# Granules from two parts of the batches, aligned to the end of an expert's rows, with 17 granule turns written into the last steps of attention

### Which function is being tuned?

```python
x = x + attn0(layernorm(x))      # 16 heads, causal softmax, output projection
x = x + moe0(layernorm(x))       # 8 experts, top 2: relu(x @ W1[e] + b1[e]) @ W2[e] + b2[e]
x = x + attn1(layernorm(x))
x = x + moe1(layernorm(x))       # 8 experts, top 2: (silu(x @ w0[e]) * (x @ w1[e])) @ wo[e]
# a token's two expert outputs are weighted by a softmax over its two gates and added
```

### What was edited?

The 32 batches are cut into two parts, the first 26 and the last 6. Each has its own count and its own table of granules (59 and 19 turns, 78 in all, for 72 before). A granule is laid so that the last one of an expert in a part ends at the expert's last row of that part; the first one then begins up to 255 rows early, in rows of the part before (computed twice, with equal results) or in 256 spare rows that lie ahead of every expert and are written once, at the start of the kernel. The fills behind an expert's rows are gone. The table of the first part is worked out by DVE in steps 1 and 2 of attention's drain, that of the second in step 6. The first 17 granule turns are written into the slots of drain steps 3 to 7 (`TURN_AT`); the loads for them wait for the first part's table and rows alone. The loads of turn 17 and later wait for all rows and the second table. Layer 1's preparation of the up weights moves to drain steps 2 and 3. Token numbers change so that one partition's rows of `back_dram` are contiguous in DRAM (`(p n) d` for `(n p) d`). The layer 0 output bias moves to the space of the raw up weights, so the raw up weights of layer 1 are loaded once all granules of layer 0 are through.

The diff, cut to its core:

```diff
-GRANULES = 72
+EARLY = 26
+GRANULES_A = ((EARLY * 512 + 8 * 255) // GRANULE)
+GRANULES_B = (((32 - EARLY) * 512 + 8 * 255) // GRANULE)
+GRANULES = GRANULES_A + GRANULES_B
 UNROLL = 12
-STRIDE = TOKENS + GRANULE
+STRIDE = GRANULE + TOKENS
 ROW = D + 2
 SPILL = EXPERTS * STRIDE
+TURN_AT = ({(3, 4): 0, (3, 8): 1, (4, 1): 2, (4, 4): 3, (4, 7): 4, (4, 10): 5, (5, 1): 6, (5, 4): 7, (5, 7): 8, (5, 10): 9,
+            (6, 1): 10, (6, 4): 11, (6, 7): 12, (6, 10): 13, (7, 3): 14, (7, 7): 15, (7, 10): 16},
+           {(3, 5): 0, (3, 9): 1, (4, 5): 2, (4, 9): 3, (5, 5): 4, (5, 8): 5, (5, 11): 6, (6, 1): 7, (6, 3): 8, (6, 5): 9,
+            (6, 7): 10, (6, 9): 11, (6, 11): 12, (7, 2): 13, (7, 5): 14, (7, 8): 15, (7, 11): 16})
+LAST_STATIC = 17
...
-def pipeline(eng, count, deepest, slots, work, also=None, unroll=RING):
+def pipeline(eng, count, deepest, slots, work, also=None, unroll=RING, done=0):
...
-    for i in range(first):
+    for i in range(done, first):
...
+        turns = TURN_AT[layer]
+
         def with_attention(i, slot):
-            if i == count + 3 + layer and slot < EXPERTS:
-                prepare(0, slot)
+            step = i - count - layer
+            if step == 2 and slot >= 9:
+                for k in range(3 * (slot - 9), min(3 * (slot - 8), EXPERTS)):
+                    prepare(0, k)
+            if layer and step == 3 and slot >= 8:
+                for k in range(2 * (slot - 8), 2 * (slot - 7)):
+                    prepare(1, k)
+            table(step, slot)
+            if (step, slot) in turns:
+                feed_forward(lambda back: Batch(turns[(step, slot)] - back, None, GRANULES, UNROLL), 0)
...
-        table()
-        pipeline(eng, GRANULES, 8, 1, feed_forward, unroll=UNROLL)
+        pipeline(eng, GRANULES, 8, 1, feed_forward, unroll=UNROLL, done=len(turns))
...
-        b_down = x_row[:, :, :, :, :].rearrange("p r s t c -> p (r s t c)")[:, 0:EXPERTS * D]
+        b_down = raw_up[:, :, :].rearrange("p e h -> p (e h)")[:, 0:EXPERTS * D]
...
-        back_view = [back_dram[s * TOKENS:(s + 1) * TOKENS, :].rearrange("(n p) d -> p n d", p=P) for s in range(PICKS)]
+        back_view = [back_dram[s * TOKENS:(s + 1) * TOKENS, :].rearrange("(p n) d -> p n d", p=P) for s in range(PICKS)]
...
-        BU, BH, BX, BY = ((2, 3), (4, 7)), (0, 1), 6, 5
+        BU, BH, BX, BY = ((2, 3), (4, 1)), 0, 6, (1, 7)
...
-        def fill(eng, e):
-
-            at = eng.value_load(starts[0:1, e:e + 1], min_val=0, max_val=SPILL)
-            eng.dma_start(rows_dram[bass.ds(at, GRANULE), :].rearrange("(p t) c -> p t c", t=TILES), spare[:, :, :]).then_inc(filled, 16)
...
+            sp.wait_ge(spare_ok, 1)
+            for k in range(EXPERTS + 1):
+                sp.dma_start(rows_dram[k * STRIDE:k * STRIDE + GRANULE, :].rearrange("(p t) c -> p t c", t=TILES), spare[:, :, :]).then_inc(filled, 16)
...
-                sp.wait_ge(starts_ok, layer + 1)
-                if layer == 0:
-                    sp.wait_ge(spare_ok, 1)
-                    sp.dma_start(rows_dram[SPILL:SPILL + GRANULE, :].rearrange("(p t) c -> p t c", t=TILES), spare[:, :, :]).then_inc(filled, 16)
-                for e in range(EXPERTS // 2):
-                    fill(sp, e)
+                sp.wait_ge(table_ok, 2 * layer + 1)
                 for r in range(RING):
-                    sp.wait_ge(rows_sent[r], 64 * TURNS[r] * (layer + 1))
-                if layer == 0:
-                    sp.dma_start(b_down, w["b2"].rearrange("e d -> (e d)").partition_broadcast(P)).then_inc(b_in, 16)
-                sp.wait_ge(table_ok, layer + 1)
-                sp.wait_ge(filled, 16 * (1 + EXPERTS * (layer + 1)))
+                    sp.wait_ge(rows_sent[r], 64 * (TURNS[r] * layer + (EARLY - r + RING - 1) // RING))
+                sp.wait_ge(filled, 16 * (1 + EXPERTS))
 
                 def granule(at, slot):
                     b = at(0)
                     if b.exists:
                         back = at(UNROLL)
+                        if layer == 0 and b.least == 4:
+                            sp.wait_ge(up_split, EXPERTS)
+                            sp.dma_start(b_down, w["b2"].rearrange("e d -> (e d)").partition_broadcast(P)).then_inc(b_in, 16)
+                        if b.least == LAST_STATIC:
+                            for r in range(RING):
+                                sp.wait_ge(rows_sent[r], 64 * TURNS[r] * (layer + 1))
+                            sp.wait_ge(table_ok, 2 * layer + 2)
...
-                    sp.wait_ge(up_split, EXPERTS)
+                    sp.wait_ge(F["raw_ok"], GRANULES)
...
-                ins = nc.gpsimd.memset(expert_rows[:, :, e:e + 1], float(STRIDE // P * e))
+                ins = nc.gpsimd.memset(expert_rows[:, :, e:e + 1], float(STRIDE // P * e + GRANULE // P))
...
-                        ins = nc.gpsimd.iota(number, pattern=[[TOKENS, PICKS], [P, TILES]], base=0, channel_multiplier=1)
+                        ins = nc.gpsimd.iota(number, pattern=[[TOKENS, PICKS], [1, TILES]], base=0, channel_multiplier=TILES * BATCHES)
                     else:
-                        ins = nc.gpsimd.tensor_scalar(number, x_row[:, (b.ring + RING - 1) % RING, :, :, D + 1].bitcast(I32), SEQ, None, ALU.add)
+                        ins = nc.gpsimd.tensor_scalar(number, x_row[:, (b.ring + RING - 1) % RING, :, :, D + 1].bitcast(I32), TILES, None, ALU.add)
...
-                def table():
-                    act.wait_ge(starts_ok, layer + 1)
-                    act.wait_ge(spare_ok, 1)
-                    for e in range(EXPERTS // 2, EXPERTS):
-                        fill(act, e)
-                    if layer:
-                        for e in range(EXPERTS):
-                            prepare(1, e)
-                    act.wait_ge(table_ok, layer + 1)
...
+                        if b6.least in (EARLY, BATCHES - 1):
+
+                            counted = taken[:, (b6.ring if b6.least == EARLY else (b6.ring + 1) % RING), 0:1, :]
+                            nc.tensor.matmul(ps[:, BA, 0:2 * EXPERTS].rearrange("p (a e) -> p a e", a=2), ones_b[:, :], counted.broadcast_to([P, 2, EXPERTS]), start=True, stop=False, skip_group_check=True)
+                            nc.tensor.matmul(ps[:, BA, EXPERTS:2 * EXPERTS], ones_b[:, :], expert_rows[:, 0, :], start=False, stop=True, skip_group_check=True).then_inc(count_ps, 1)
...
+                    if b0.least == LAST_STATIC:
+                        pe.wait_ge(table_ok, 2 * layer + 2)
                     if b2.exists:
+                        if b2.least == 0:
+                            pe.wait_ge(table_ok, 2 * layer + 1)
+                            pe.wait_ge(S["p_exp"], after_all * UNITS)
+                            pe.wait_ge(S["o_rows_ok"], after_all)
+                            pe.wait_ge(up_split, EXPERTS * (1 + 2 * layer))
...
+                        if b6.least in (EARLY, BATCHES - 1):
+                            part = int(b6.least != EARLY)
+                            dve.wait_ge(count_ps, 2 * layer + part + 1)
+                            after(dve, R["pos_ps"], b6, 1, 1, base)
+                            nc.vector.tensor_copy(ends[:, part, :, :].rearrange("p a e -> p (a e)"), ps[:, BA, 0:2 * EXPERTS]).then_inc(tab, 1)
                         rows_of(b6)
...
-                def table():
...
+                def table(step, slot):
+                    if step == 1 and slot >= 6:
+                        table_part(0, slot - 5)
+                    if step == 2 and slot <= 10:
+                        table_part(0, slot + 7)
+                    if step == 6 and slot <= 8:
+                        table_part(1, 2 * slot + 1)
+                        if slot < 8:
+                            table_part(1, 2 * slot + 2)
+
+                def table_part(part, k):
+
+                    count_e, many_e, need_e, sums_e, upto_e, delta_e, past_j, gone_j, e_j, b_j = table_space(part)
+                    first, span = (0, GRANULES_A) if part == 0 else (GRANULES_A, GRANULES_B)
+                    to = tables[:, :, first:first + span]
+                    dve.wait_ge(tab, TAB * (2 * layer + part) + k)
+                    if k == 1 and part == 0:
+                        ins = nc.vector.tensor_copy(count_e, ends[:, 0, 0, :])
+                    if k == 1 and part == 1:
+                        ins = nc.vector.tensor_tensor(count_e, ends[:, 1, 0, :], ends[:, 0, 0, :], ALU.subtract)
...
+                    if k == 6:
+                        ins = nc.vector.scalar_tensor_tensor(out=start_e[:, 0:EXPERTS], in0=upto_e, scalar=-float(GRANULE), in1=ends[:, part, 1, :], op0=ALU.mult, op1=ALU.add)
...
+                    if k == 12:
+                        ins = nc.vector.scalar_tensor_tensor(out=b_j, in0=j_lane[:, 0:span], scalar=float(GRANULE), in1=b_j, op0=ALU.mult, op1=ALU.add)
+                    if k == 13:
+                        ins = nc.vector.tensor_scalar(to[:, 0, :], b_j, start_e[:, 0:1], float(SPILL), ALU.add, ALU.min)
```

(104 more changed lines are left out.)

38 lines of the change are left out of this document (5 added, 33 removed).

### Where does the old version spend its time?

How to read it: one execution, slowest core, us unless ns; L and a number is a source line. 1 busy time by engine, 2 the same in 40 slices (tenths; PEclk the granted TensorE clock), 3 DMA queues, 4 the chain that set the end, 5 groups by cost and what they waited for, 6 DMA issues and landing times.

```text
span 1671.7 us, 48495 instructions
## 1 busy us (share of the span) xinstructions
PE 1476.5 (88%) x13238; PEld 1226.0 (73%) x13239; DVE 1213.5 (73%) x3717; ACT 1061.2 (63%) x2437; POOL 1143.1 (68%) x1649
## 2 busy tenths in 40 slices
PE   1999999999999839999469999999999975999970
PEld 1688888888888638888347777777777754999970
DVE  5788888888888645555268888888888865555544
ACT  3577777778787716666337777777877763544530
POOL 4347777777777747777535788888888774666660
PEclk9999999999999959999779999999999986999995
DMA  6112222221212033333222232232222213332219
GB/s 186 57 45 68 65 63 68 60 68 58 70 57 70 21 104 93 97 93 96 79 76 71 77 89 85 78 88 79 81 84 79 77 48 94 90 88 84 82 45 298
DMA packets 150456, 138.37 MB, mean 83 GB/s; under 512 B 23566, under 2 KB 139164, under 8 KB 150368
## 3 DMA queue, kind: packets, MB, share of 16 engines
q1 hardware_dynamic: 131808, 102.36, 22.3%
q0 software_dynamic: 17408, 33.87, 6.2%
q10 hardware_dynamic: 1152, 1.07, 0.2%
HBM read 46.58 MB, written 42.37 MB: 53 GB/s over the span
## 4 chain that ended last, share of the span: by engine, by line
PE 64%; issue 11%; POOL 8%; DVE 5%; DMA 4%; SPq 3%; ACT 3%; POOLq 0%; DVEq 0%; ACTq 0%
PE ps L835 11%; PE ps L849 10%; PE ps L810 9%; PE ps L971 7%; PE ps L808 6%; POOL back_dram L597 4%; PE ps L987 4%; PE ps L899 2%; SPq L396 2%; PE ps L979 2%; DVE neg_max L1118 2%; PE ps L883 2%; PE ps L860 2%; PE ps L871 2%; PE ps L930 2%
## 5 line engine op out<-in xcount | busy, mean ns | idle before, releaser
L637 ACT ACTIVATE probs<-ps 128x512 f32<-128x512 f32 x768 | 454.7, 605 | 139.1 <-PE ps L835 128.3
L1118 DVE TENSOR_REDUCE neg_max<-ps 128x4 f32<-128x512 f32 x768 | 504.7, 681 | 22.0 <-PE ps L810 17.8
L554 POOL TENSOR_SCALAR_AFFINE_SELECT probs<-probs 128x512 f32<-128x512 f32 x512 | 319.4, 639 | 150.6 <-ACT probs L637 144.2
L810 PE MATMUL ps<-kz,q_stack 96*128 96x512 f32 x768 | 421.9, 553 | 0.0
L597 POOL DMA_INDIRECT back_dram<-probs x288 | 282.8, 982 | 160.7 <-issue 118.8
L835 PEld LDWEIGHTS ps<-q_stack,kz 128*128 128x128 f32 x2048 | 332.3, 191 | 55.0 <-ACT probs L637 11.6
L835 PE MATMUL ps<-q_stack,kz 128*128 128x256 f32 (+1 forms) x2048 | 357.8, 277 | 3.0 <-ACT probs L637 1.6
L546 POOL DMA_INDIRECT rows_dram<-x_row,row_at x256 | 262.0, 1023 | 51.0 <-issue 46.6
L849 PE MATMUL ps<-probs,v_pad 128*32 128x256 f32 (+1 forms) x4096 | 219.5, 332 | 3.1 <-POOL probs L554 3.1
L808 PE MATMUL ps<-mask_b,ident_b 128*128 128x512 bf16 x512 | 201.3, 393 | 12.0 <-DMA kz<-halves 6.7
L987 PE MATMUL ps<-w_down,probs 128*128 x1152 | 159.3, 281 | 6.4 <-ACT probs L727 4.8
(11 more groups left out here) (177 smaller groups left out, 3084.0 us busy)
## 6 DMA issues: line engine op xcount, KB each, us to landing
kz<-halves SPq DMA_DIRECT2D x768, 32.0 KB
q_stack<-halves SPq DMA_DIRECT2D x192, 128.0 KB
probs<-rows_dram SPq DMA_DIRECT2D x144, 130.0 KB, 2.1
y_back<-back_dram SPq DMA_DIRECT2D x64, 128.0 KB
probs<-back_dram SPq DMA_DIRECT2D x16, 512.0 KB, 7.0
back_dram<-probs POOLq DMA_INDIRECT x288
rows_dram<-x_row,row_at POOLq DMA_INDIRECT x256
out<-X SPq DMA_DIRECT2D x8, 512.0 KB, 6.0
```

What stands on the lines that cost most here:

```text
L554: nc.gpsimd.affine_select(out=view, in_=view, compare_op=ALU.is_ge, fill=0.0, base=0, pattern=[[0, SLOTS], [1, P]], channel_multiplier=-1) ...
L637: nc.scalar.activation(dst, ps[:, BT[u % 2], :].rearrange("p (c q) -> p c q", q=SEQ if kind < 2 else P), ACT.Exp, scale=SCALE)\
L810: nc.tensor.matmul(bank, q_stack[0:96, b.ring, g, qt * P:(qt + 1) * P], kz[0:96, b.ring, g * SLOTS:(g + 1) * SLOTS, kt * P:(kt + 1) * P], ...
L1118: nc.vector.tensor_reduce(neg_max[:, b.ring, (0, 1, 1)[kind], (0, 0, 1)[kind], g * SLOTS:(g + 1) * SLOTS], ps[:, BS[u % 3], :].rearrange(" ...
```

### What were the times without the change?

| what | before |
|---|---|
| median of 3 runs | 1675.33 us (1674.6 to 1676.09) |
| profiled execution, its own time | 1673.81 us |
| its span in the profile | 1671.7 us |
| PE busy, share of the span | 1476.5 us, 88% |
| PE weight loads busy | 1226.0 us, 73% |
| DVE / ACT / POOL busy | 1213.5 / 1061.2 / 1143.1 us |
| PE in the chain that ended last | 64% (issue 11%, POOL 8%) |
| layer 0, end of the drain to the first granule, 595 to 615 us: PE busy | 1.1 of 20 us |
| the same in layer 1, 1390 to 1400 us: PE busy | 0 of 10 us |
| final stage, 1640 to 1672 us: PE busy, DMA | 0 us, 297 GB/s |

### What did the forecast say?

PE was taken to bound the feed-forward, POOL as second limit in layer 0. 58 - 34 - 16 - 5 = 3 us, plus 6 is 9, plus 7 in the final stage: 16 us less, 1659 us, range 1645 to 1676.

### Faster or slower?

The edit hardly moved the run time (+0.38%).

| what | before | with the change |
|---|---|---|
| median time | 1675.03 us (1674.41 to 1676.09, 6 runs) | 1681.28 us (1677.09 to 1684.34, 6 runs) |
| ratio to before | | 1.0038, 95% interval 1.0027 to 1.0049 |
| profiled execution, its own time / span | 1673.81 / 1671.7 us | 1684.34 / 1682.2 us |
| PE / DVE / ACT / POOL busy | 1476.5 / 1213.5 / 1061.2 / 1143.1 us | 1515.0 / 1241.0 / 1083.7 / 1166.4 us |
| PE in the chain that ended last | 64% (POOL 8%, DVE 5%, ACT 3%) | 61% (POOL 6%, DVE 8%, ACT 5%) |

The kernel became slower by 6.3 us.

What follows compares the result with a forecast made beforehand.

Steps and rivals of the forecast that it cites:

- The price of the extra turns: Feed-forward of both layers: six more turns a layer, at 2.69 and 2.98 us a turn, cost 34 us.
- The start of the first granule: Start of each feed-forward: the first granule, no longer waiting for the drain, comes 31 and 27 us earlier, 58 us together.
- What the drain takes back: Attention's drain, with turns between its steps: 16 us for PE and 5 us for POOL come off the earlier start.
- perhaps 8 us of PE in each layer: Attention's last chain (projection, norm, gating, sending), walked between the turns: its matmuls and waits cost PE this much.
- 5 us for POOL: Layer 0: scatters at about 2.8 us a turn, while POOL still sends the last batches' rows, take off 5 us.
- PE does not restart cold and the fills are gone: Both layers: a gain of about 6 us, added to the 3 us left from start, turns and drain.
- The final stage: End of the kernel: waits for loads in eight steps mostly go with longer runs in DRAM, 7 us less.
- The strongest way to the other side: Drain: in-order engines stall on attention's chain, half of 58 us kept, 34 us stand: about 1685 us; chance of slower 0.15.

### Why was the prediction wrong?

The forecast was 16 us less; the kernel became 6.3 us slower. The main cause: the change buys its early start with six more granule turns in each layer, 34 us, and of the 58 us by which the first granule comes earlier only 30 us are left at the end of attention's drain. With the same tables cut to the old 72 turns, enough for these inputs, the kernel took 1645.83 us, 35.4 us less than the change and 29.5 us less than before.

- **The price of the extra turns was right.** It was put at 34 us from the old pace. With 72 turns the stretches behind attention were 17.3 and 18.1 us shorter, and the time 35.4 us.
- **The start of the first granule was right.** Put at 31 and 27 us earlier; against attention's last PV matmul (probabilities times values) it was 31.1 and 26.8 us.
- **What the drain takes back was mis-sized; this is the step that failed.** It was put as "perhaps 8 us of PE in each layer" and 5 us for POOL, with 6 us gained because PE does not restart cold and the fills are gone, 15 us net. The traces show 28 us: at the 18th granule, the first behind the drain, the lead had shrunk from 31.1 to 13.9 us and from 26.8 to 16.0 us. The first turns did run cold. In layer 0 PE worked on them at a granted clock of 0.50, its lower level, from 585 to 601.7 us, where it was busy 11.3 of 16.7 us, and once more for 3.4 us from 612 us; in the kernel before the first turns ran at this level for 7.4 us (613.8 to 621.2). In layer 1 it was 17.4 us, and 6.3 us before. So a gain was booked where a cost was; how large it is was not isolated.
- **In layer 0 writing turns into the drain gave nothing at all, since POOL sets the end of that layer.** With all turns put behind attention, layer 0 took 245.2 us from its last PV matmul to its last scatter, against 245.0 us. The prediction took PE for the limit and POOL for a second one, worth 5 us, though its own figure for POOL, about 2.8 us a turn, stood above the 2.69 us that it read for a turn. In the kernel before POOL waited for no other engine from layer 0's second scatter to its last: 1.35 us a scatter, and the two of a turn come to 2.70 us. With the change this run of DMAs almost without a wait starts at 611.6 us, with all turns behind attention at 617.0 us; but there are 161 DMAs left in it, seven late sends among them, instead of 156, and both end at 826 us. Each such DMA holds POOL 0.98 us, mostly with 0.30 us of idle time before it. The Trainium skill's page "DMA: Bandwidth & Descriptors" calls descriptor generation "small, variable" in its section on the anatomy of a DMA from POOL; how much of the 0.98 us that is, no run here shows. About 9.5 us of idle work added on POOL in the drain lengthened the stretch by 7.7 us. PE is close behind: of 20.9 us of matmuls added there, 9.5 us came through. In layer 1, where PE is busy 172.95 of 173 us behind the drain (1447 to 1620 us), the interleaving gave 8.5 us. With every turn behind attention the first granule still came 19.6 and 21.3 us after the last PV matmul, 15.5 and 12.0 us earlier than before. That comes from the rest of the change: the early table, the loads that no longer wait for all rows, the fills that are gone. These were not taken apart.
- **Three costs were not in the sum.** The nine writes of spare rows at the start hold SyncE's queue 8.11 us, and the first load of attention starts 1.35 us later (30.48 for 29.13 us; in three other kernels with these writes at 29.67 to 31.16 us). The two attention stages are 2.4 and 4.1 us longer. DVE's work on the first table can make at most 0.8 and 1.8 us of that, since attention was already 1.6 and 2.3 us behind the kernel before when it began (at 563 and 1361 us); what makes those 2.3 us in layer 1 was not isolated. The up weights of layer 1, loaded after layer 0's last granule, delay the last scatters' landing by 3 us; with that load early again the stretch was as before, while the time, 1681.84 us, could not tell.
- **The final stage was right in kind, mis-sized in amount.** 7 us were expected of the longer runs, 4.6 us came. With the old order put back alone the stage took 45.3 us again and the kernel 1687.43 us.

With the traces' numbers the sum is -58 + 34 + 28 + 2.4 + 4.1 + 3.2 - 4.6 = +9 us, against +10.5 between the two profiled executions. So of the 25 us by which this sum lies above the forecast of -16, the drain makes 13, the costs put at nothing 9.7 and the final stage 2.4.

The strongest way to the other side had been named: half of the 58 us is kept while the 34 us stand, about 1685 us. Half of the lead is what was kept, but this way was held unlikely (0.15 for slower). Its own terms give 1675 + 34 - 29 = 1680 us, and 1673 us with the 7 us of the final stage; that 1685 us lies near the measured time rests on the costs put at nothing, and so on luck. How the 28 us divide between the cold clock, the waits of attention's last chain and POOL was not isolated further.

### What carries over to other kernels?

An earlier start is worth what is left of it where the next stage is in its steady pace; measure that lead there, not at the first instruction. Find the engine that has no gap in the stage that follows: here it was POOL in layer 0, and the turns moved forward on the other engines gave nothing, because its run of DMAs started only 5.4 us earlier and had five more in it. Before a table is split to start earlier, count the padding that each part adds: here it cost 34 us where 30 us of the lead were left, while the same split at the old number of turns, enough for these inputs though not for all, is 29.5 us faster than before.

### What did the runs show of the hardware that had not been expected?

Loads of 512 B rows ran at 286 GB/s and the same bytes in 4 KB runs at 354 GB/s in the final stage, before the stores begin. Nine DMAs of 130 KB held SyncE's queue 0.90 us each, where one plain load of 1 MB held it 0.43 us (another load, of `X`, 0.89 us). An indirect DMA held POOL 0.98 us, and 1.29 us passed in the median from one to the next, over whole stretches of layer 0. And the changed kernel's runs spread over 7.3 us where those of the kernel before spread over 1.7 us. With no turn in the drain they spread over 1.4 us, but with the turns there and the added matmuls over 1.8 us and at 72 turns over 3.0 us, so the turns alone do not make that spread; what does was not looked into.
